# Routed experts of a four-layer network: tiles normalised in turned form two ahead, and a tile's gates turned by one product

**Profile.** One profiled execution on the slowest core, in us unless ns is written; L12 is line 12 of the kernel. 1 busy time (PEld: TensorE's weight loads), 2 busy tenths in 40 slices (PEclk: granted clock), 3 DMA queues, 4 the chain that ended last, 5 costly groups with the idle time before them and its releaser, 6 DMA issues. The chain is left out here.

```text
span 1914.4 us, 51089 instructions
## 1 busy us (share of the span) xinstructions
PE 1705.4 (89%) x21120; PEld 788.8 (41%) x21120; DVE 915.8 (48%) x1920; ACT 912.6 (48%) x1210; POOL 521.6 (27%) x692
## 2 busy tenths in 40 slices
PE   7989999998998899789888877999999587699998
PEld 3543444433333333233777762444443232233333
DVE  3544444534665556430566654444543277243433
ACT  3225555554555344444444436355555500655554
POOL 0001222220000254501566652022222055032223
PEclk8999999998999899899899988999999898799999
DMA  5003223220000566057234411223232030134242
GB/s 241 12 11 71 64 46 89 45 45 34 12 1 23 132 147 144 18 202 289 77 100 133 138 42 69 45 56 79 45 89 46 5 37 3 41 93 112 73 112 61
DMA packets 64242, 147.46 MB, mean 77 GB/s; under 512 B 35512, under 2 KB 35640, under 8 KB 59920
## 3 DMA queue, kind: packets, MB, share of 16 engines
q1 hardware_dynamic: 64144, 146.22, 28.4%
HBM read 106.07 MB, written 25.44 MB: 69 GB/s over the span
## 5 line engine op out<-in xcount | busy, mean ns | idle before, releaser
L1295 ACT ACTIVATE ARENA<-PS,W 128x1024 f32<-128x1024 f32 x384 | 406.6, 1111 | 248.3 <-PE PS L1228 164.8
L1127 POOL TENSOR_TENSOR ARENA<-ARENA 128x512 f32<-128x512 f32 x168 | 214.2, 1275 | 786.7 <-DVE ARENA L1417 786.1
L1200 PE MATMUL PS<-ARENA,W 64*128 64x512 f32 x1536 | 358.3, 606 | 3.4 <-DVE ARENA L1348 3.4
L1228 PE MATMUL PS<-ARENA,W 128*64 128x512 f32 x1536 | 350.8, 599 | 2.6 <-DVE ARENA L1417 2.6
L1417 DVE SCALAR_TENSOR_TENSOR ARENA<-PS,W,ARENA 128x512 f32<-128x512 f32 x192 | 143.3, 750 | 325.7 <-PE PS L1228 304.8
L1200 PEld LDWEIGHTS PS<-ARENA,W 64*128 64x128 f32 x1536 | 141.0, 187 | 205.4 <-issue 104.5
L1228 PEld LDWEIGHTS PS<-ARENA,W 128*64 128x64 f32 x1536 | 101.8, 136 | 214.6 <-issue 206.5
L635 POOL TENSOR_TENSOR ARENA<-ARENA 128x512 f32<-128x512 f32 x56 | 71.0, 1268 | 296.3 <-DVE ARENA L969 294.7
L2346 PE MATMUL PS<-ARENA 32*32 32x32 f32 x8448 | 103.2, 197 | 5.7 <-issue 5.4
L807 ACT ACTIVATE ARENA<-PS,W 128x1024 f32<-128x1024 f32 x64 | 67.9, 1111 | 68.8 <-PE PS L711 68.8
L2346 PEld LDWEIGHTS PS<-ARENA 32*32 32x32 f32 x8448 | 93.4, 106 | 8.6 <-issue 6.1
(11 more groups left out here) (249 smaller groups left out, 2352.6 us busy)
## 6 DMA issues: line engine op xcount, KB each, us to landing
ARENA<-scratch_g SPq DMA_DIRECT2D x64, 768.0 KB, 9.6
ARENA<-scratch_g SPq DMA_DIRECT2D x64, 256.0 KB, 3.9
W<-w_dram SPq DMA_DIRECT2D x1, 7307.5 KB, 25.1
ARENA<-XN SPq DMA_DIRECT2D x12, 512.0 KB, 3.8
ARENA<-XN SPq DMA_DIRECT2D x24, 256.0 KB, 2.5
scratch_x<-ARENA SPq DMA_DIRECT2D x8, 512.0 KB, 3.9
scratch_b<-ARENA SPq DMA_DIRECT2D x8, 512.0 KB, 4.1
scratch_z<-ARENA SPq DMA_DIRECT2D x8, 512.0 KB, 3.9
```

The source lines that it names most:

```text
L1127: nc.gpsimd.tensor_tensor(SUM[:, k, :], SUM[:, k, :], TMP[:, e % 2, :], ALU.add)\
L1200: last = mm(PS[:, (u % UPS) * R + r, :], w(layer + "_w1", b * 128, (b + 1) * 128, half(r)), XS[half(r), t % 2, :], start=True, stop=True)
L1228: last = mm(PS[half(r), out_of(e), :], w(layer + "_w2", b * C, (b + 1) * C), H[:, u % HS, r * T:(r + 1) * T], start=part == 0, stop=part = ...
L1295: f(H[:, u % HS, :], PS[:, at:at + R, :].rearrange("p a b -> p (a b)"), ACT.Gelu, bias=w(layer + "_b1", b, b + 1)).then_inc(e_gelu.sem, 1)
```

**Starting point.**

| | us |
|---|---|
| runs (median) | 1925.29 |
| runs (lowest, highest) | 1923.63, 1930.69 |
| span of the profiled execution | 1914.4 |
| PE busy | 1705.4 (89%) |
| PEld, DVE, ACT busy | 788.8, 915.8, 912.6 |
| POOL busy | 521.6 (27%) |
| DMA, mean share of 16 engines | 28.4% |
| mean granted clock of TensorE | 0.950 |

**Computes.**

```python
x = x + _L0_conv_ref(_ln_c(x), ...)                  # linear attention; L1 similarity, L2 scan, L3 involution
t = _to_tokens(x)
t = t + _L0_ffn_ref(_ln_t(t), ...)                   # L1, L2, L3 likewise
...
def _ln_t(v, eps=1e-05):                             # over the 64 channels of a token
    return (v - mean(v)) / sqrt(var(v) + eps)
...
logits = xf @ Wg + bg                                # 8 experts
w_dense = softmax over the two largest logits, 0 elsewhere
for e in range(8):
    h = gelu(xf @ W1[e] + b1[e])                     # 64 -> 256 (L0, L2, L3) or 128 (L1)
    out = out + w_dense[:, e:e + 1] * (h @ W2[e] + b2[e])
```

**Patch.** In L0, L2 and L3 a tile is now turned by four transposes (L1077 of the kernel after, `turn_in`), so that tokens lie on the partitions and channels along them: DVE sums the channels and subtracts the mean (`center`, L1243 and L1244), ACT squares (L1178), DVE sums the squares, finds 1/sqrt and multiplies (`invert`, L1251 to L1265), four transposes turn the tile back (L1085, `turn_back`), and ACT copies it into `XS` (L1183). The logits come from `XS` (L1093). The table `LEAD` says that these steps are two tiles ahead, and ranking, gates and their turn one ahead. The gates' turn is one product (L1100) of all four groups of 128 tokens (64 columns of weights), and they lie in DRAM and in `WB` by groups: four pieces of 1 KB or 3 KB a partition and DMA, where there was one of 4 KB or 12 KB. In L3 (`renorm=True`) the same steps give both scales, `layer_norm_twice` and the DMAs of its results are gone, and the logits are multiplied by the ratio of the scales. In L1 only the gates' turn, copy, and layout change.

```diff
-        def layer_norm_twice(once, twice, src):
...
         def experts(layer, over_all=False, norms=1, router=None):
...
-                        for g in range(G):
-                            last = mm(PS[0:GW, SIDE, g * TOK:(g + 1) * TOK], GATES[:, c * G + g, :], w("ident"),
-                                      start=True, stop=True)
-                        last.then_inc(g_turned.sem, 1)
+                        mm(PS[0:G * GW, SIDE, 0:TOK], GATE[:, c * GR:(c + 1) * GR, :].rearrange("p a e -> p (a e)"),
+                           w("ident"), start=True, stop=True).then_inc(g_turned.sem, 1)
...
-        def deep_experts(layer, norms=1, router=None, out=None):
+        def deep_experts(layer, renorm=False, out=None):
...
-            if norms:
-                order = ["center", 0, 1, "logits", 2, 3, "scale", 4, 5, "turn", 6, 7]
-                after_scale = {0: 0, 2: 2, 4: 4, 6: 6, "center": -1, "logits": 1, "scale": 3, "turn": 5}
-                at_last = {3: 1, 5: 3, 7: 5}
-                pe_at = {0: "center", 0.5: "logits", 2: "scale", 3: "turn"}
-                act_at = {(0, 1): "square", (1, 1): "widen", (2, 1): "bend", (3, 1): "rows"}
-                dve_at = {-1: "keep", 1: "invert", 3: "rank norm", 4: "weigh"}
-            else:
-                order = [0, 1, "logits", 2, 3, 4, 5, "turn", 6, 7]
...
-                pe_at = {1: "logits", 3: "turn"}
-                act_at = {(1, 3): "bend", (3, 1): "rows"}
-                dve_at = {1: "rank", 3: "weigh"}
+            LEAD = {"in": 2, "turn": 1, "back": 2, "logits": 2, "center": 2, "square": 2, "invert": 2, "copy": 2,
+                    "rank": 1, "bend": 1, "weigh": 1, "rows": 1}
+            order = [0, 1, "in", 2, 3, "turn", 4, 5, "back", 6, 7, "logits"]
+            after_scale = {0: 0, "in": 1, 2: 2, "turn": 3, 4: 4, "back": 5, 6: 6, "logits": 7}
+            pe_at = ["in", "turn", "back", "logits"]
+            act_at = {(0, 3): "bend", (1, 2): "square", (2, 1): "rows", (3, 1): "copy"}
+            dve_at = {-1: "rank", 0: "weigh", 1: "center", 2: "invert"}
...
-                                sp.dma_start(WB[half(r), k, lo:hi, :],
-                                             gates[p, r:r + 1, lo:hi, :].to_broadcast([C, hi - lo, T]))\
+                                sp.dma_start(WB[half(r), k, :, lo * TOK:hi * TOK],
+                                             gates[p:p + 1, :, r, lo * TOK:hi * TOK]
+                                             .to_broadcast([C, G, (hi - lo) * TOK]))\
...
+                    def turn_in(p):
+                        behind("in", p - 2)
+                        for g in range(G):
+                            last = nc.tensor.transpose(PS[:, out_of("in"), g * TOK:(g + 1) * TOK],
+                                                       X[:, p * T + g * TOK:p * T + (g + 1) * TOK], w("ident"))
+                        last.then_inc(ln_centered.sem, 1)
...
-                        for g in range(G):
-                            last = mm(PS[0:GW, out_of("turn"), g * TOK:(g + 1) * TOK], GATES[:, g, :], w("ident"),
-                                      start=True, stop=True)
-                        last.then_inc(g_turned.sem, 1)
+                        mm(PS[0:G * GW, out_of("turn"), 0:TOK], GATE.rearrange("p a e -> p (a e)"), w("ident"),
+                           start=True, stop=True).then_inc(g_turned.sem, 1)
...
+                        elif e == 1 and t + 1 < NT:
+                            pe.wait_ge(g_taken.sem, g_taken.at(t + 2))
+                        elif e == 3 and t + 2 < NT:
+                            pe.wait_ge(ln_taken.sem, ln_taken.at(t + 3))
+                        elif e == 5 and t + 1 < NT:
+                            pe.wait_ge(g_rows.sem, g_rows.at(t + 2))
+                        elif e == 7 and t + 2 < NT:
+                            pe.wait_ge(ln_normed.sem, ln_normed.at(t + 3))
...
+                    turn_in(0)
+                    fill(UPS * R - 1, 4)
+                    turn_back(0)
+                    fill(UPS * R - 1, 1)
+                    logits(0)
+                    turn_in(1)
+                    for u in range(BAT):
+                        up(u)
+                    transpose(0)
+                    turn_back(1)
+                    pe.wait_ge(g_rows.sem, g_rows.at(1))
+                    logits(1)
...
+                    def copy(p):
+
+                        act.wait_ge(ln_varied.sem, ln_varied.at(p + 1))
+                        nc.scalar.copy(XS[:, p % 2, :], PS[:, out_of("back"), :]).then_inc(ln_normed.sem, 1)
...
+                    square(0)
+                    copy(0)
+                    square(1)
+                    bend(0)
+                    for u in range(BAT):
+                        bend_up(u)
+                    rows(0)
+                    copy(1)
...
+                    def center(p):
...
+                        step(v.tensor_reduce(TOTAL, turned, AX.X, ALU.add))
+                        v.scalar_tensor_tensor(by_image(CEN), over_channels(TOTAL), -1.0 / C, turned,
+                                               ALU.mult, ALU.add).then_inc(ln_taken.sem, 1)
...
+                        step(v.tensor_reduce(TOTAL, by_image(SQ), AX.X, ALU.add))
+                        if renorm:
+                            step(v.tensor_scalar(VAR[:, 0:GR], TOTAL, 1.0 / C, LN_EPS, ALU.mult, ALU.add))
+                            step(v.tensor_scalar(VAR[:, GR:], TOTAL, (1.0 + LN_EPS) / C, LN_EPS * LN_EPS,
+                                                 ALU.mult, ALU.add))
...
+                        v.tensor_tensor(by_image(CEN), by_image(CEN), over_channels(EXPERT_INV), ALU.mult)\
+                            .then_inc(ln_scaled.sem, 1)
+                        if renorm:
+                            step(v.tensor_tensor(RATIO, VAR[:, GR:], EXPERT_INV, ALU.mult))
+                            step(v.tensor_tensor(RATIO, RATIO, INV[:, 0:GR], ALU.mult))
...
+                    center(0)
+                    invert(0)
+                    rank(0)
+                    center(1)
+                    weigh(0)
+                    invert(1)
...
-        once = ARENA[:, ROUTED]
-        layer_norm_twice(once, XN, X)
-        deep_experts("L3", norms=0, router=once,
+        deep_experts("L3", renorm=True,
                      out=out_dram.rearrange("(q r) c s -> q (r c) s", r=R))
```

More of the change, by code:

```diff
@@ L459, in layer_norm @@
                 ln_normed.base += NT
-        def layer_norm_twice(once, twice, src):
[L463 to L507, removed]
-                                .then_inc(ln_normed.sem, 1)
-                            nc.vector.tensor_tensor(tile(twice, t), PS[:, k, :], INV2[:, k, :], ALU.mult)\
-                                .then_inc(ln_twice.sem, 1)
-            for c in (ln_centered, ln_squared, ln_varied, ln_normed, ln_twice):
-                c.base += NT
-            for c in (ln_log, ln_inverted):
-                c.base += 2 * NT
@@ new lines, in turn_back @@
+                    def turn_back(p):
+                        behind("back", p - 2)
+                        pe.wait_ge(ln_scaled.sem, ln_scaled.at(p + 1))
+                        for g in range(G):
+                            last = nc.tensor.transpose(PS[:, out_of("back"), g * TOK:(g + 1) * TOK],
+                                                       CEN[:, g * TOK:(g + 1) * TOK], w("ident"))
+                        last.then_inc(ln_varied.sem, 1)
+                    def logits(p):
+                        behind("logits", p - 2)
+                        pe.wait_ge(ln_normed.sem, ln_normed.at(p + 1))
@@ L1167, in scale @@
-                    def scale(p):
-                        behind("scale", p - 1)
-                        pe.wait_ge(ln_log.sem, ln_log.at(p + 1))
-                        for g in range(G):
-                            last = mm(PS[:, out_of("scale"), g * TOK:(g + 1) * TOK],
-                                      WIDE[:, g, :], w("ident"), start=True, stop=True)
-                        last.then_inc(ln_scaled.sem, 1)
                     def transpose(p):
@@ L1308, in _ @@
                                     bend_up(u)
[L1309 to L1310 removed]
+                                what = act_at.get((n, j))
+                                if what and t + LEAD[what] < NT:
+                                    prepare(what, t + LEAD[what])
                 @block.vector
@@ L1432, in _ @@
                             tile_of(i * 2 + k, k, i)
-                    tile_of(NT - 2, 0, NT // 2 - 1)
-                    tile_of(NT - 1, 1, NT // 2 - 1, more=False)
-            if not norms:
-                for c in e_input:
-                    c.base += NT // 2 * INPUT
+                    tile_of(NT - 2, 0, NT // 2 - 1, ahead=1)
+                    tile_of(NT - 1, 1, NT // 2 - 1, ahead=0)
             e_hidden.base += NT * NB
```

235 lines of the change are left out of this document (78 added, 157 removed).

**Outcome.**

| us | before | after |
|---|---|---|
| runs beside each other, first set: median (lowest, highest) | 1924.46 (1921.86, 1930.69) | 1905.03 (1902.73, 1907.56) |
| the same kernel again, later: median (lowest, highest) | 1930.20 (1922.18, 1938.17) | 1904.07 (1901.11, 1907.51) |
| span, mean clock of the profiled execution | 1914.4, 0.950 | 1900.8, 0.939 |

The account below looks back on a forecast made before the run. PE's list was taken to bound the loops. Loops and entries, 2 x (-14.2 + 6.2) + (11.0 - 20.4), with +3.0 for slow clock and -5.0 in L1, gave -27.4: 1925.3 to 1898 us, range 1879 to 1915.

Parts of the forecast that it names:

- PE's pieces and the loops: Deep tiles: four transposes 0.60 us, gates' turn 0.35, logits 1.0; loops -14.2 in L0 and L2, +11.0 in L3.
- Case 4: Four transposes cost what four plain products do, 1.09 us instead of 0.60: 1919 us, chance 0.04.
- The wait at expert 4: PE waits each deep tile for expert 3's multiplication, behind `invert`: 0.85 us in L0 and L2, 1.45 in L3.
- Cases 2 and 3: At expert 4, PE doesn't wait: 1879 us, chance 0.15; or waits 0.95 us longer, POOL holding `invert`: 1915, 0.12.
- The entries: Up to first `down`: +6.2 us in L0 and L2, -20.4 in L3, plus 1.0 each for slow clock.
- 26.2 for the chain: L0's and L2's entries, first product to first `down`, counted at 26.2 us where 20.05 stood before.
- rival 5: Entries cost 4 us more each, by slow clock throughout and gate loads late for expert 0: 1910 us, chance 0.05.
- DMA: "costed at nothing": Gate loads in four times as many pieces cost nothing, having about 24 us from rows' copy to use.
- L1's 5.0: L1's gain from the gates' turn: -3.8 us from six loop turns, -0.6 for each of two entry turns.
- Outside the span: The runs' median lies 10.9 us above the profiled span of 1914.4, and this was kept for the forecast time.

Follow-up runs that it names:

- e1: Kernel after with `invert` on DVE behind expert 3's multiplication, no longer behind expert 2's; 1892.61 us, ratio 0.982 to the kernel before.
- e5: Kernel of e2 with two more idle products in the entry's last gap, ahead of `turn_back(1)`; 1903.74 us, ratio 0.987 to the kernel before.
- e4: Kernel after with gates kept in DRAM and `WB` by experts, their turn still one product; 1903.38 us, ratio 0.989 to the kernel before.
- e8: Kernel before with only the gates' turn by one product in all four expert steps, gates still kept by experts; 1910.36 us, ratio 0.991.
- e3: Kernel before with only the gates' part: turn by one product and layout by groups, in all four expert steps; 1921.85 us, ratio 0.998.
- e7: Kernel after with the edits of e1, e6 and e4 together; 1861.33 us, ratio 0.965 to the kernel before.
- e2: Kernel after with more idle products in the deep entries: two ahead of `turn_back(0)`, three between third and fourth `up`; 1903.85 us, ratio 0.988.
- e6: Kernel after with entries reordered: three `up` ahead of `turn_back(1)`, three gelus ahead of `bend(0)` and `square(1)`; 1891.98 us, ratio 0.980.
- e10: Kernel after, unchanged, run once more beside the kernel before; 1904.07 us, ratio 0.987.

**Why the prediction was right, and where it was not.**

- **PE's pieces and the loops: right.** 0.58, 0.31, 0.59 and 0.99 us for 0.60, 0.35, 0.60 and 1.0; loops -18.5 for -17.4. Case 4 (transposes at the plain products' price) is out, and with it the spacing of 1.1 us that the figure in the Trainium skill (TensorE: Matmul & The Clock Gate, Part 4: PE-mode transpose) would have given for four: these float32 transposes took 0.58.
- **The wait at expert 4: right in place, cause and size.** 0.76 us in L0 and 1.64 in L3 for 0.85 and 1.45, and e1 removed it by moving `invert` alone. Cases 2 and 3 are out: the 512-element steps take 0.69, and no step in that stretch was held by POOL. In L0's tile POOL's addition runs from 278.05 to 279.33, and the first two-input step begins at 280.19. By the rule that two-input DVE steps and GpSimd exclude each other (the Trainium skill, SBUF — State Buffer, Who interferes with whom) none had to wait; the trace agrees.
- **The entries: the step that failed.** "I add 1.0 for each entry, +3.0; the bounds are 0 and twice that" was mis-sized; 26.2 for the chain was right (25.93 at full clock in e5). The clock costs 3.9 us in L2 and at least 3 in each of the others. I priced a stretch as long as in the earlier trace rows, where a gap of 3.04 was followed by one slow batch. Here it lasted 13.65 us, over nearly all that PE still had to do before its first `down`, as it already had ahead of L3's loop in the trace of before. This is rival 5 by the first of its two mechanisms (clock slow, not gate loads late), at two thirds of its size: it had 0.05 and deserved far more. The timed runs of e5 do not show the gain that its entries do; this reading rests on the traces.
- **DMA: "costed at nothing" failed in L1.** The deep loops did hide the slower landing. L1's first tile did not: gates there are used from 9 us after they are written, and the second pair of loads landed at 646.84 for a step that began at 647.10. That and what follows it is the 2.6 missing of L1's 5.0, of which e4 gives back 2.3. I had argued it for a loop's 24 us and not for the first tile.
- **Outside the span:** 10.9 us was the spread of before's own executions. It did not enter the forecast difference. It cancels only if the other kernel's median lies as far above the trace that it is compared with, and the one read was the shortest of 30.
- **Not asked by the forecast:** which part brings the gain. e8 has 1004.9 us in these stages and after 1004.6: the gates' turn by one product, kept by experts, gives the whole gain by itself. What turned tiles two ahead add depends on the layout: beside gates by experts nothing that counts (e4 1004.2 for e8's 1004.9), beside gates by groups 9.7 us (after 1004.6 for e3's 1014.4), where the longer entries give the slower loads their time. Their saving on PE went into expert 4's wait (the loops' 20 us of e1) and, in L0 and L2, into entries 10 us longer each. With both mended (e7) they do pay: the deep stages take 807 us there and 843 in e8.

**What to carry to other kernels.**

Where one engine is the bound, look for what stands in its way by naming, for each of its waits, the last step queued ahead of the release: moving one table entry by one expert took 20 us out of the loops, as much as the whole change gave. In a stage's entry, order independent work of the first tile ahead of the second tile's chain; a gap of PE can cost twice, once idle and once in the slow clock behind it, so look in the trace for the longest slow stretch and price by that. Check the first tile apart from the loop for every transfer that is slowed. A profile of one execution says what stages take, not what the median is. Where a view names what ended a wait of several causes, compare it with the landing time of the load, as in e8's first tile.

**What the runs showed of the hardware.**

- Gaps of PE and the granted clock in L2's entry: behind gaps of 2.59 and 3.41 us it was half (1.2 GHz) for 13.65 us; in e2, with 0.9 and then 2.67, for 6.8; in e6, with 2.61 and 2.00, for 3.4; in e5, with none over 0.9 behind its first product, never. The same gap does not always bring a fall: behind that of 2.6 in L2 the clock fell in e1, e4 and e7, for 3.4 to 6.8 us, and not in after, e10 and e6. Nor had every fall such a gap: in e8's L0 it fell 1.5 us behind a gap of 0.84, for 6.8 us, where L2, with 0.79, stayed at full clock. What decides stays open.
- One product that turns the gates costs 0.2 us of a tile (33.87 less 33.11 leaves 0.22 of the 0.98 that four cost).
- Loads of 768 KB land in 11.6 us in pieces of 3 KB (11.0 to 12.2 in the other kernels with it) and in 9.5 in pieces of 12 KB (to 9.7); of 256 KB in 5.9 (1 KB) and 4.0 (4 KB). A write of 64 rows of 512 bytes to scattered places had no cost that the stages show.
- The steps of `invert` took 0.17 and 0.69 us, as their like did in before; the sum over 512 elements kept its 0.69 with POOL's addition beside it for 0.5 us. The wait at expert 4 came from the order of the steps and not from one that took longer.
